# A new order of the same instructions on all engines in a cross-attention and feed-forward kernel

### What does this kernel compute?

```python
def layer(x, ctx, mask, Wq, Wk, Wv, Wo, Win, bin_, W1, b1, W2, b2, Wout, bout):
    q, k, v = heads(layernorm(x) @ Wq.T), heads(ctx @ Wk.T), heads(ctx @ Wv.T)
    logits = einsum('bhqd,bhkd->bhqk', q, k) / sqrt(32)
    probs = softmax(where(mask == 0, -1e9, logits))
    x = x + merge(einsum('bhqk,bhkd->bhqd', probs, v)) @ Wo.T
    s = layernorm(x) @ Win + bin_                       # 64 units
    h = relu(s[..., None] * W1 + b1)                    # 16 inner values of each unit
    g = einsum('btmh,mh->btm', h, W2) + b2
    return x + g @ Wout + bout
```

### What does the change do?

No instruction is added, removed or resized, and no buffer changes. The order of calls within a step changes: in `fill_step` and `drain_step` on all five engines, in `loop_step` on SyncE (issue of transposes and loads), GpSimd, ScalarE and TensorE, while VectorE's `loop_step` stays as it is. The ring orders follow in `FILL` and `DRAIN`. The core of the loop, engine by engine (TensorE's is given whole, as the two orders, since its textual diff is interleaved with that of the other steps):

```diff
 SyncE, loop_step
                 if ffn:
                     reload(step, 1)
+                    next_keys(step)
                 if soft:
                     next_values(step)
-                if ffn:
-                    next_keys(step)
...
                     turn_x(step, 2)
+                    turn_x(step, 3)
                 if soft:
                     turn_h(step, 0)
-                if ahead:
-                    turn_x(step, 3)
 GpSimd, loop_step
                 if ahead:
                     x_low(step, 0)
+                    x_low(step, 1)
                 if soft:
                     divide(step, 5)
-                if ahead:
-                    x_low(step, 1)
 ScalarE, loop_step
+                if front:
+                    q_part(step, 0)
                 if soft:
                     exps(step, 2)
-                if front:
-                    q_part(step, 0)
...
+                if back:
+                    a_part(step, 1, 0)
                 if front:
                     q_part(step, 1)
                 if back:
-                    a_part(step, 1, 0)
                     a_part(step, 1, 1)
...
                     x_normal(step, 0)
                     x_part(step, 0)
+                if front:
+                    q_part(step, 2)
+                if ahead:
                     x_normal(step, 1)
-                if front:
-                    q_part(step, 2)
-                if ahead:
                     x_part(step, 1)
+                    x_normal(step, 2)
                 if soft:
                     exps(step, 6)
                 if ahead:
-                    x_normal(step, 2)
+                    x_normal(step, 3)
                 if front:
                     q_part(step, 3)
                 if back:
                     s_part(step)
                 if ahead:
-                    x_normal(step, 3)
                     x_part(step, 2)
                 if soft:
                     h_normal(step, 0)
                     h_normal(step, 1)
+                if ahead:
+                    x_part(step, 3)
                 if back:
                     relus(step, 0)
                     relus(step, 1)
-                if ahead:
-                    x_part(step, 3)
```

The core of fill and drain on VectorE, ScalarE and TensorE:

```diff
 VectorE, fill_step
                     maxima(step, 1)
+                    maxima(step, 2)
                     sums(step, 0)
-                    maxima(step, 2)
                     maxima(step, 3)
                     sums(step, 1)
                 if ahead:
                     x_statistics(step, 0)
+                if soft:
+                    ffn_weights(step)
+                    maxima(step, 4)
+                if ahead:
                     x_statistics(step, 1)
 ScalarE, fill_step
+                if late:
+                    wq_parts(step)
                 if ahead:
                     x_normal(step, 0)
+                    x_part(step, 0)
                     x_normal(step, 1)
...
                 if late:
                     late_values(step)
                 if ahead:
+                    x_normal(step, 3)
                     x_part(step, 2)
+                    x_part(step, 3)
 TensorE, drain_step
                 if ffn:
                     ffn_g(step, 0)
                     ffn_pre(step, 4)
+                    ffn_pre(step, 5)
                 if soft:
                     logits(step, 0)
...
+                if ffn:
+                    ffn_out(step, 1)
                 if back:
                     ffn_in(step)
...
                 if ffn:
                     ffn_out(step, 2)
                 if back:
-                    ffn_in(step)
                     ffn_pre(step, 0)
```

More of the change, by code:

```diff
@@ L550, in fill_step @@
                     turn_p(step, 3)
+                    place_rest(step)
                 if ahead:
                     turn_x(step, 0)
+                    turn_x(step, 1)
                 if soft:
@@ L605, in drain_step @@
                 soft, back, ffn = (SOFT in step.parts, BACK in step.parts, FFN in step.parts)
+                if ffn:
+                    next_keys(step)
+                    reload(step, 1)
                 if back:
@@ L609, in drain_step @@
                 if ffn:
-                    reload(step, 1)
+                    reload(step, 0)
                 if back:
                     turn_p(step, -2)
-                if ffn:
-                    next_keys(step)
-                if back:
                     turn_p(step, -1)
@@ L621, in drain_step @@
                     turn_p(step, 3)
+                    next_values(step)
                 if back:
@@ L766, in fill_step @@
                 if soft:
+                    add_bout(step, 0)
+                    h_low(step, 0)
                     h_low(step, 1)
+                    add_bout(step, 1)
             def loop_step(step):
@@ L828, in drain_step @@
                     p_low(step, 0)
+                    p_low(step, 1)
                     divide(step, 2)
-                    p_low(step, 1)
                     divide(step, 3)
@@ L837, in drain_step @@
                     h_low(step, 3)
+                    add_bout(step, 2)
                 if soft:
                     divide(step, 4)
-                if back:
-                    add_bout(step, 2)
-                if soft:
                     back_rstd(step, 0)
@@ L846, in drain_step @@
                 if soft:
+                    divide(step, 5)
                     add_bout(step, 0)
-                    divide(step, 5)
                     h_low(step, 0)
@@ L1049, in fill_step @@
                 if ahead:
+                    x_normal(step, 3)
                     x_part(step, 2)
+                    x_part(step, 3)
                 if soft:
+                    exps(step, 6)
                     h_normal(step, 0)
+                if late:
+                    late_wo(step)
+                if soft:
                     h_normal(step, 1)
                     h_part(step, 0)
[L1055 to L1058 removed]
+                    exps(step, 7)
                     h_part(step, 1)
[L1060 to L1062 removed]
             def loop_step(step):
@@ L1090, in loop_step @@
                 if soft:
+                    exps(step, 2)
                     p_part(step, 0)
@@ L1118, in loop_step @@
                     x_part(step, 0)
-                    x_normal(step, 1)
                 if front:
@@ L1122, in loop_step @@
                 if ahead:
+                    x_normal(step, 1)
                     x_part(step, 1)
+                    x_normal(step, 2)
                 if soft:
@@ L1162, in drain_step @@
                     p_part(step, -2)
[L1163 to L1167, removed]
                 if ffn:
@@ L1170, in drain_step @@
                 if soft:
-                    exps(step, 2)
-                    p_part(step, 0)
-                    exps(step, 3)
-                if front:
-                    q_part(step, 0)
+                    exps(step, 0)
+                if back:
+                    p_part(step, -1)
+                if soft:
+                    exps(step, 1)
                 if ffn:
@@ L1178, in drain_step @@
                 if soft:
+                    p_part(step, 0)
+                if front:
+                    q_part(step, 0)
+                if soft:
+                    exps(step, 2)
+                    exps(step, 3)
                     p_part(step, 1)
@@ L1188, in drain_step @@
                 if soft:
+                    p_part(step, 3)
                     exps(step, 4)
-                    p_part(step, 3)
                     exps(step, 5)
+                    exps(step, 6)
                     a_part(step, 0, 0)
@@ L1197, in drain_step @@
                     h_normal(step, 3)
+                    h_part(step, 3)
+                if soft:
+                    exps(step, 7)
                 if front:
                     q_part(step, 2)
[L1200 to L1205, removed]
                 if soft:
@@ L1211, in drain_step @@
                     h_normal(step, 1)
-                    exps(step, 7)
                     h_part(step, 0)
+                if front:
+                    q_part(step, 3)
                 if back:
                     relus(step, 0)
-                    relus(step, 1)
                 if soft:
@@ L1219, in drain_step @@
                 if back:
+                    relus(step, 1)
                     relus(step, 2)
@@ L1410, in fill_step @@
                 if soft:
-                    maxima(step, 4)
                     maxima(step, 5)
@@ L1415, in fill_step @@
                 if soft:
-                    ffn_weights(step)
                     a_low(step, 0, 0)
+                if late:
+                    key_lows(step)
+                if soft:
+                    maxima(step, 6)
                     a_low(step, 0, 1)
+                    sums(step, 2)
+                if late:
+                    wq_lows(step)
+                if soft:
+                    maxima(step, 7)
```

(94 more changed lines are left out.)

64 lines of the change are left out of this document (20 added, 44 removed).

### Where does the old version spend its time?

How to read it: one execution, slowest core, us unless ns; L and a number is a source line. 1 busy time by engine, 2 the same in 40 slices (tenths; PEclk the granted TensorE clock), 3 DMA queues, 4 the chain that set the end, 5 groups by cost and what they waited for, 6 DMA issues and landing times.

```text
span 878.5 us, 17231 instructions
## 1 busy us (share of the span) xinstructions
PE 752.8 (86%) x6482; PEld 352.6 (40%) x6482; DVE 625.4 (71%) x1134; ACT 515.9 (59%) x833; POOL 619.6 (71%) x627
## 2 busy tenths in 40 slices
PE   6777759898989898999989898989898998979455
PEld 4433425353534444443435353534344443424121
DVE  2236468787878787887878787878888787787322
ACT  2425434848384766757474948385765758473513
POOL 6115396969697886979796969697796979595720
PEclk9889969899999999999989999989999998999877
DMA  8523454594849595777668584959486866565511
GB/s 331 149 53 80 87 119 86 113 203 108 205 81 210 109 190 111 179 147 169 132 134 193 114 187 103 218 91 202 99 184 143 183 119 120 85 132 85 132 49 72
DMA packets 329676, 120.95 MB, mean 138 GB/s; under 512 B 317295, under 2 KB 317959, under 8 KB 329595
## 3 DMA queue, kind: packets, MB, share of 16 engines
q1 hardware_dynamic: 329019, 119.22, 62.9%
q10 hardware_dynamic: 576, 0.64, 0.2%
HBM read 22.77 MB, written 16.78 MB: 45 GB/s over the span
## 4 chain that ended last, share of the span: by engine, by line
PE 48%; DVE 13%; ACT 12%; POOL 11%; issue 8%; DMA 6%; SPq 1%; POOLq 0%; ACTq 0%; DVEq 0%
PE mm_banks L1626 11%; PE tr_banks L1626 11%; PE mm_banks L1730 5%; PE mm_banks L1684 5%; PE lg_banks L1665 4%; ACT inner L985 3%; PE mm_banks L1740 3%; DMA xT<-x_parts 3%; PE lg_banks L1658 3%; POOL xr L713 2%; POOL h_space L703 2%; ACT x_normed L916 2%; PE tr_banks L1721 2%; DVE stats L1348 2%; DVE xr L1345 2%
## 5 line engine op out<-in xcount | busy, mean ns | idle before, releaser
L1626 PE MATMUL tr_banks<-xT,wqT 128*128 128x512 f16 x768 | 182.7, 390 | 11.9 <-DMA xT<-x_parts 9.3
L736 POOL TENSOR_TENSOR p_parts<-probs,p_parts 128x616 f16<-128x616 f32 x128 | 171.9, 1357 | 26.0 <-ACT p_parts L965 25.8
L1626 PE MATMUL mm_banks<-woT,aT 128*128 128x512 f16 x768 | 171.1, 379 | 6.7 <-issue 4.5
L730 POOL TENSOR_TENSOR probs<-probs,row_inv 128x616 f32<-128x616 f32 x128 | 154.6, 1217 | 5.0
L957 ACT ACTIVATE probs<-probs 128x616 f32<-128x616 f32 x128 | 91.1, 712 | 64.2 <-DVE probs L1316 63.7
L1316 DVE TENSOR_TENSOR probs<-lg_banks,row_max 128x616 f32<-128x616 f32 x128 | 102.4, 800 | 34.7 <-POOL p_parts L736 24.5
L1312 DVE TENSOR_REDUCE row_max<-lg_banks 128x8 f32<-128x616 f32 x128 | 99.8, 779 | 29.0 <-PE lg_banks L1665 29.0
L1626 PEld LDWEIGHTS tr_banks<-xT,wqT 128*128 128x128 f16 x768 | 74.0, 100 | 114.5 <-issue 35.2
L937 ACT ACTIVATE h_space<-xr,shift,rstd 128x512 f32<-128x512 f32 x64 | 48.9, 805 | 115.8 <-POOL shift L693 115.8
L1326 DVE TENSOR_REDUCE row_sum<-probs 128x8 f32<-128x616 f32 x128 | 98.1, 786 | 21.1 <-ACT probs L957 19.6
L1626 PEld LDWEIGHTS mm_banks<-woT,aT 128*128 128x128 f16 x768 | 72.9, 98 | 99.8 <-issue 14.6
(11 more groups left out here) (92 smaller groups left out, 977.8 us busy)
## 6 DMA issues: line engine op xcount, KB each, us to landing
xr<-in_x SPq DMA_DIRECT2D x32, 512.0 KB, 5.1
out_x<-xr SPq DMA_DIRECT2D x32, 512.0 KB, 3.1
v_now<-v_blocks SPq DMA_DIRECT2D x6, 384.0 KB, 5.4
pT<-p_parts SPq DMA_TRANSPOSE x128, 3.7
k_blocks<-kT_all SPq DMA_DIRECT2D x64, 19.2 KB, 3.0
pT<-in_L_xattn_Wk SPq DMA_DIRECT2D x1, 1024.0 KB, 9.0
wq_raw<-in_L_xattn_Wq SPq DMA_DIRECT2D x1, 1024.0 KB, 12.9
qT<-in_L_xattn_Wv SPq DMA_DIRECT2D x1, 1024.0 KB, 15.0
```

The costliest lines, as they stand in the source:

```text
L730: pool.tensor_tensor(block_of(k), block_of(k), inv, ALU.mult).then_inc(probs_ready, 1)
L736: pool.tensor_tensor(p_parts[:, k % PS, 1, 0:2 * LW], probs[:, k % 4, :], p_parts[:, k % PS, 0, 0:2 * LW], ALU.subtract).then_inc(p_lowere ...
L1626: last = pe.matmul(bank, stationary(a, c), moving(b, c), start=(n == 0), stop=(n == len(passes) - 1))
```

### How long did it take before?

| | |
|---|---|
| median of three runs | 879.2 us |
| profiled execution: own time | 880.34 us |
| profiled execution: span | 878.5 us |
| TensorE (PE) matmul busy | 752.8 us, 86% |
| VectorE (DVE) busy | 625.4 us, 71% |
| GpSimd (POOL) busy | 619.6 us, 71% |
| ScalarE (ACT) busy | 515.9 us, 59% |
| mean granted TensorE clock | 0.931 of full speed |

### What was expected?

The prediction took the loop to be bound by a relay of engines, ending on ScalarE's queue. It summed 879.2 + 6 (loop) - 3 (fill and drain) to about 882 us, with a range of 866 to 894 us.

### Did it help?

The kernel now needs 1.9% more time.

The changed kernel takes 894.65 us (median of 4 runs, 894.31 to 895.52) against 878.96 us before (median of 4 runs, 878.3 to 879.46). The ratio is 1.0187, with a 95% interval from 1.0166 to 1.0207. The profiled execution took 894.73 us; its span is 892.9 us, 14.4 us longer than before.

The account below looks back on a forecast made before the run.

Parts of the forecast that it names:

- a relay through VectorE, GpSimd and ScalarE: Loop steps: no single engine holds the kernel; from 530.3 us the chain of waits runs almost only through ScalarE.
- filling TensorE's longest wait: TensorE's wait for `s_parts`: `logits(7)` fills 1.0 to 1.7 us each, 13 to 22 us in all, little on the path.
- `s_part` starts 0.8 us later behind `x_normal(3)`: ScalarE's loop order: `s_part` about 0.8 us later; two operations directly behind the one they read cost 0.3 us of stall.
- `logits(1)` ahead of `pre(6)`: TensorE's loop: `logits(1)`, said now to stand before `pre(6)`, can hold back `relu(6)` by 0.2 us.
- the sum of +0.5 us a step: Loop: the ScalarE stall and the `relu(6)` delay together, +0.5 us a step, +6 us over 13 steps.
- give back 3 us: Fill and drain: maxima before sums cut some of 6.7 us of logits' waits, against later first normalised rows; -3 us.
- a filled wait keeps the clock up: TensorE behind the filled wait: full-clock logits, earlier relus, 1 us a step saved, about 866 us; any faster result 0.36.

### Why it became slower, and where the prediction was right and wrong

The main cause is the new loop order of TensorE together with that of ScalarE; each put back alone gives back about half. The kernel went from 878.96 to 894.65 us, by 15.7 us. With TensorE's loop order alone put back it took 887.8 us, with ScalarE's alone put back 887.7 us; with the loop orders of all engines put back 880.2 us. The loop orders of SyncE and GpSimd were not tried alone; the sums leave 0.7 us for them. 13.85 of the 14.4 us of span lie in twelve periods of the loop, 1.15 us each, all between the first `x_normal` of a step and the first query matmul of the next, where a relay runs: ScalarE's `s_part`, VectorE's low part, TensorE's `pre` (the product ahead of a relu), ScalarE's relu, TensorE's `g` (the product of the relus). Three parts of it grew, by the mean starts in the two traces:

- 0.35 us: the fourth relu ends later (12.20 to 12.55 us behind `x_normal(0)`).
- 0.39 us: from there to `pre(4)`, that is the end of `g(0)`, 1.24 to 1.63 us. A matmul of `g` takes 0.62 us at the full clock and 1.06 us at half. In an ordinary step of the kernel before, the half clock had passed when `g(0)` began; after the change `g(0)` starts inside it. The move of `logits(7)` into the wait ahead of the first `pre` does this: that move alone made the 1.24 us 1.83, the move of `logits(0)` alone left it at 1.22. On the page the 256 `g` matmuls went from 71.3 us (678 ns each) to 85.2 us (788 ns each).
- 0.45 us: from `pre(4)` to `relu(7)`, 3.15 to 3.60 us, since `logits(0)` stands between `pre(4)` and `pre(5)`. That move alone made it 3.57 us.

The halves are not two separate prices. In eight of the twelve steps either order alone costs nearly what both do (5.2 and 5.3 us of 6.7); in the other four (3, 4, 9 and 10) both together cost 7.2 us where either alone costs 1.6. In those four ScalarE waits 0.4 to 0.8 us for a transpose ahead of the relus, and the granted clock from `x_normal(0)` to the next query matmul is 0.83 to 0.84 in place of 0.91.

Point by point:

- That the step is a relay through VectorE, GpSimd and ScalarE, and that its end lies on ScalarE's queue: right. ScalarE was busy for 17.89 of the 17.98 us from `x_normal(0)` to `q(0)` before, and the rest of the period is 28.8 us in every kernel that ran.
- That filling TensorE's longest wait, that for `s_part`'s result, with `logits(7)` gains nothing: right in that nothing is gained, wrong in that it is free. That move alone took 884.2 us against 878.9. The forecast had the fill handed back one for one; in fact the logits that now run in the wait no longer keep TensorE occupied behind it, its waits for relus rose from 6.9 to 16.2 us, and the half clock lasted longer: the mean granted clock fell from 0.931 to 0.912, which at two levels of 1 and 0.5 is 2 x 0.088 x 882.6 = 155 us at half against 2 x 0.069 x 878.5 = 121 us. Over all runs it was 0.908 to 0.923 with the move and 0.927 to 0.940 without. Why the clock stayed at half longer is not shown.
- That `s_part` starts 0.8 us later behind `x_normal(3)` and that 0.3 us of it reach the relus: the start was 1.07 us later and the end of the fourth relu 0.35 us, so this term was of the right size. The reason given, two operations that follow directly on the one they read, was not tried alone. With ScalarE's order near the relus put back but for `x_normal(3)`, still ahead of `s_part`, the kernel took 892.5 us, and `relu(0)` waited 0.16 us for the first `pre`. But against the kernel with all of ScalarE's order put back, its steps 1 to 9 took no longer (429.7 and 429.8 us); the difference of its profiled execution lies in steps 10 to 12 and ahead of the loop. `x_part(3)`, now ahead of the relus, waited 0.64 us for a transpose in one step; in three others it was `x_part(2)`, which both orders have ahead of the relus, by 0.38 to 0.76 us. How much of ScalarE's share belongs to which move stays open.
- That `logits(1)` ahead of `pre(6)` holds back `relu(6)` by 0.2 us: wrong, and misread from the change. `logits(1)` stands between `pre(5)` and `pre(6)` in both orders; the block that moved is `logits(0)`. From `relu(5)` to `relu(6)` the means are 1.27 us before and 1.29 us after.
- The step that failed is the sum of +0.5 us a step, which was 1.15 us (6 against 13.85 us over the loop). It left out the move of `logits(0)` from the front of the step to between `pre(4)` and `pre(5)`, and it put the move of `logits(7)` at nothing. The second alone cost 5.4 us, as said. The first alone took 885.9 us against 879.1, with `relu(5)` 0.37 us and the next `q(0)` 0.52 us later in the mean. So of the three parts above the sum held the first, 0.35 us, and neither the 0.39 us of `g(0)` nor the 0.45 us behind `pre(4)`.
- That fill and drain (the steps ahead of the loop and behind it) give back 3 us: wrong in the sum. With only these new the kernel took 880.2 us against 879.1. In the changed kernel the drain was 1.7 us shorter, but the first `x_normal(0)` of the loop came 2.3 us later (155.27 against 152.98 us). As much and more lies ahead of the very first `x_normal(0)` (28.65 against 26.09 us). Copies of the query weights now stand before it on ScalarE, so it starts 3.6 us behind the last key copy in place of 0.3; and the start of the first key copy differs by 2.4 to 2.5 us between traces of kernels with the same code there. From that first `x_normal(0)` to the one of loop step 1 it is 126.6 us against 126.9: the logits' waits fell from 4.9 to 1.7 us, which was the term that the forecast saw, but the wait for the transposed rows went from 8.7 to 11.0 us and a wait of 6.1 us for a query copy by VectorE is new.
- That a filled wait keeps the clock up, which was the strongest way to a faster kernel: it did not. The mean clock was 0.929 with the whole change, against 0.931, and 0.912 with that move alone.

The two single moves on TensorE cost 6.8 and 5.4 us, TensorE's whole loop order 6.9 us. They don't add up; which part of each the other hides was not tried.

The order of work explains why a queue's order is the cause at all. The Trainium skill, "PSUM — Partial Sum Buffer", section "Engine vs sequencer instructions", says that the queues of ScalarE, VectorE and GpSimd are strictly first in, first out and that matmuls start and complete in program order. The trace agrees: `pre(5)` had its bank free and its input ready with `pre(4)`, and started 1.1 us later, directly behind `logits(0)`. The Trainium skill's "TensorE: Matmul & The Clock Gate", section "Part 3: Packing small matmuls — row/col tiling", says that matmuls in different tiles of the array run concurrently. The trace agrees for `g`, whose four products go to four groups of 32 columns: with all inputs ready its eight matmuls of 0.62 us each took 1.22 us together; the eight of `g(4)`, at the same full clock but with relus arriving one by one, took 2.66 us.

### What carries over to other kernels?

Before a matmul is moved into a wait, ask which engine paces that stretch and what the matmul covered where it stood. Here ScalarE was busy for 17.9 of 18.0 us, so TensorE's wait had no price, and the moved matmuls left new short waits behind. In a relay of short operations between two engines, look for foreign work between two links that follow each other: here one block of logits of 1 us between two `pre` cost 0.7% of the kernel's time over 13 steps. The sum of an engine's waits is a poor guide to an order: it was 43.9 us after and 44.0 us before for the largest, with the kernel 1.9% slower.

### What did the runs show of the hardware?

The granted clock of TensorE fell to half in nearly every loop step, behind a wait of only 2.8 us that followed over 30 us of matmuls with hardly a gap (501.5 to 534.7 us in the kernel before). From `x_normal(0)` to `q(0)` it was 0.82 to 0.91 in eleven of the twelve steps counted there and 1.00 in one. What lay in the half-clock stretch made the difference: logits took 0.72 + 0.95 us in place of 0.43 + 0.58 us with no cost to be seen where ScalarE was busy for 17.89 of 17.98 us, while `g(0)` in it (1.06 us a matmul in place of 0.62) moved all that follows. With a shorter wait of 1.95 us and more short waits behind it the clock stayed down for longer, at a mean of 0.52 between `pre(0)` and `pre(4)` against 0.71 with one wait of 2.8 us. That the short waits are the reason is not shown.
